# Six more groups of zero products on TensorE early in a macaron MoE and Mamba kernel

**Trace summary.** One profiled execution on the slowest core, in us unless ns is written; L12 is line 12 of the kernel. 1 busy time (PEld: TensorE's weight loads), 2 busy tenths in 40 slices (PEclk: granted clock), 3 DMA queues, 4 the chain that ended last, 5 costly groups with the idle time before them and its releaser, 6 DMA issues.

```text
span 279.5 us, 4524 instructions; the slowest of 8 cores (275.2 to 279.5 us)
## 1 busy us (share of the span) xinstructions
PE 238.1 (85%) x1398; PEld 192.3 (69%) x1398; DVE 178.4 (64%) x474; ACT 160.0 (57%) x324; POOL 138.0 (49%) x124
## 2 busy tenths in 40 slices
PE   7599999934727749979989999993999999999995
PEld 5598887823304306747738899982999898879994
DVE  1566547446998889999997356344397354865331
ACT  3457566997569862978745534454634467334450
POOL 2007453959726586249720535462227606470562
PEclk9759999995895986999999999999599999999999
DMA  3864531272542422244000000000000000000001
GB/s 67 276 170 137 174 114 38 62 243 62 142 129 69 133 111 78 77 108 118 1 1 2 0 2 0 0 4 0 0 2 1 0 2 1 1 2 0 2 1 38
DMA packets 9512, 16.56 MB, mean 59 GB/s; under 512 B 1288, under 2 KB 2832, under 8 KB 9360
## 3 DMA queue, kind: packets, MB, share of 16 engines
q1 hardware_dynamic: 9488, 16.27, 19.7%
HBM read 15.94 MB, written 0.33 MB: 58 GB/s over the span
## 4 chain that ended last, share of the span: by engine, by line
PE 52%; DVE 15%; ACT 14%; issue 10%; DMA 3%; POOL 3%; SPq 1%; ACTq 0%; DVEq 0%; POOLq 0%
PE y L752 15%; PE flow L673 10%; PE flow L674 9%; PE flow L675 9%; DVE decay L1148 7%; ACT decay L975 4%; PE misc L726 3%; DVE scan L1155 3%; DMA x<-x_dram 3%; POOL val L1235 2%; ACT xn L868 1%; PE m_c L689 1%; PE misc L706 1%; ACT L975 1%; DMA bc_sb<-bc_dram 1%
## 5 line engine op out<-in xcount | busy, mean ns | idle before, releaser
L1235 POOL TENSOR_TENSOR val<-val,spread_w 128x512 f32<-128x512 f32 x56 | 71.7, 1290 | 78.2 <-ACT spread_w L890 50.1
L673 PE MATMUL flow<-xt_hi,w_hi 128*128 128x256 f32 x240 | 78.5, 327 | 4.2 <-DVE w_lo L1002 2.7
L674 PE MATMUL flow<-xt_lo,w_hi 128*128 128x256 f32 x240 | 69.7, 290 | 0.0
L675 PE MATMUL flow<-xt_hi,w_lo 128*128 128x256 f32 x240 | 69.5, 290 | 0.0
L752 PE MATMUL y<-val,w_down 128*128 128x256 f32 x240 | 60.9, 383 | 0.8 <-POOL val L1235 0.6
L1084 DVE TENSOR_TENSOR val<-val,flow 128x512 f32<-128x512 f32 x56 | 38.1, 686 | 33.5 <-PE flow L675 22.4
L673 PEld LDWEIGHTS flow<-xt_hi,w_hi 128*128 128x128 f32 x240 | 47.6, 198 | 8.3 <-DVE xt_lo L1025 5.4
L674 PEld LDWEIGHTS flow<-xt_lo,w_hi 128*128 128x128 f32 x240 | 47.7, 199 | 0.6 <-issue 0.2
L752 PEld LDWEIGHTS y<-val,w_down 128*128 128x128 f32 x240 | 42.0, 190 | 8.1 <-POOL val L1235 2.2
L675 PEld LDWEIGHTS flow<-xt_hi,w_lo 128*128 128x128 f32 x240 | 47.4, 198 | 0.0
L898 ACT ACTIVATE val<-flow 128x512 f32<-128x512 f32 x60 | 35.0, 597 | 21.2 <-PE flow L675 13.5
(11 more groups left out here) (150 smaller groups left out, 293.0 us busy)
## 6 DMA issues: line engine op xcount, KB each, us to landing
bc_sb<-bc_dram SPq DMA_DIRECT2D x32, 256.0 KB, 3.4
stage<-split_dram SPq DMA_DIRECT2D x15, 256.0 KB, 4.8
w_down<-down_dram SPq DMA_DIRECT2D x1, 1152.0 KB, 7.9
w_down<-down_dram SPq DMA_DIRECT2D x1, 768.0 KB, 10.3
sel<-sel_dram SPq DMA_DIRECT2D x1, 288.0 KB, 8.4
stage<-split_dram SPq DMA_DIRECT2D x1, 264.0 KB, 5.9
proj<-proj_dram SPq DMA_DIRECT2D x1, 257.5 KB, 3.4
x<-x_dram SPq DMA_DIRECT2D x2, 128.0 KB, 5.0
```

The lines of the kernel that those rows point to most:

```text
L673: nc.tensor.matmul(out, w[0], xs[0], start=True, stop=False)
L674: nc.tensor.matmul(out, w[0], xs[1], start=False, stop=False)
L675: return nc.tensor.matmul(out, w[1], xs[0], start=False, stop=True)
L1235: tt(v, v, spread_of(s), ALU.mult).then_inc(cb_pool, 1)
```

**Old kernel.**

| | us |
|---|---|
| time, median of 3 runs | 282.53 (281.77 to 303.14) |
| the profiled execution's own time | 281.25 |
| its span, core 2 (the slowest) | 279.5 |
| spans of cores 0 to 7 | 275.2, 277.6, 279.5, 278.4, 277.8, 278.3, 279.3, 278.3 |
| granted TensorE clock of cores 0 to 7 | 0.938, 0.945, 0.927, 0.926, 0.932, 0.933, 0.933, 0.926 |
| busy on core 2: PE, DVE, ACT, POOL | 238.1, 178.4, 160.0, 138.0 |
| share of PE in the chain that ended last | 52% |

**Reference program.**

```python
x = L0_attn_x
x = x + 0.5 * _L0_ffn_ref(_layernorm(x), Wr, W1, W2, W3)         # top 2 of 8 experts, hidden 192
x = x + _L0_attn_ref(_layernorm(x), W_in, ...)                   # Mamba: 256 channels, 16 states
x = x + 0.5 * _L0_ffn_ref(_layernorm(x), Wr, W1, W2, W3)
x = x + 0.5 * _L1_ffn_ref(_layernorm(x), router_w, ...)          # top 2 of 8 and a shared expert, hidden 256
x = x + _L1_attn_ref(_layernorm(x), Wq, bq, ...)                 # products and a cumulative sum in Fourier space
x = x + 0.5 * _L1_ffn_ref(_layernorm(x), router_w, ...)

# _L0_ffn_ref: every expert is computed for every token and weighted by comb
h = jnp.einsum('nc,ech->neh', xf, W1)
g = jnp.einsum('nc,ech->neh', xf, W3)
y = jnp.einsum('neh,ehc->nec', jax.nn.silu(h) * g, W2)
out = jnp.einsum('nec,ne->nc', y, comb)
```

**Patch.** WARM_STEPS goes from 14 to 20, and PLAN places the twenty steps. The first six stay ahead of the first norm's transposes. Five new ones stand between those transposes (place 11 of the new order) and the first up product (23); one more stands with the one that was already between the second norm's transposes (32) and the second pair's up product (40). The other rows of PLAN are numbered anew, since all steps share one numbering. A group is unchanged:

```diff
-WARM_STEPS, WARM_PRODUCTS = 14, 5
+WARM_STEPS, WARM_PRODUCTS = 20, 5
 PLAN = {
-    "prep0": (0, 46, 1, 3, 12, 11, 10, 16, 28, 21, 35, 41, 38),
-    "prep1": (17, 44, 20, 23, 19, 29, 27, 32, 84, 39, 80, 89, 97),
+    "prep0": (3, 25, 6, 8, 11, 12, 15, 24, 36, 29, 43, 51, 53),
+    "prep1": (21, 5, 28, 30, 32, 38, 42, 44, 90, 50, 93, 104, 106),
...
-    "warm": (2, 4, 5, 6, 8, 9, 26, 40, 55, 111, 134, 181, 202, 211),
+    "warm": (0, 1, 2, 4, 7, 9, 13, 14, 16, 18, 20, 33, 39, 49, 63, 121, 140, 182, 206, 207),
...
-    "pairs": (13, 31, 18, 37, 52, 66, 30, 34, 43, 48, 57, 73, 33, 47, 51, 62, 64, 79, 58, 65, 61, 67, 69, 88,
+    "pairs": (23, 41, 27, 48, 61, 74, 40, 45, 52, 58, 68, 87, 46, 54, 57, 69, 76, 92, 65, 75, 72, 78, 85, 100,
...
```

More of the change, by code:

```diff
@@ L61 @@
 XT_SETS = 4
-WARM_STEPS, WARM_PRODUCTS = 14, 5
+WARM_STEPS, WARM_PRODUCTS = 20, 5
 PLAN = {
[29 rows of a table removed]
[L96 to L99, removed]
-    "warm": (2, 4, 5, 6, 8, 9, 26, 40, 55, 111, 134, 181, 202, 211),
-    "spread": (45, 49, 53, 59, 60, 63, 68, 78, 74, 86, 81, 90, 95, 98, 113, 127, 147, 146, 149, 152, 151, 154,
[6 rows of a table removed]
-    "pairs": (13, 31, 18, 37, 52, 66, 30, 34, 43, 48, 57, 73, 33, 47, 51, 62, 64, 79, 58, 65, 61, 67, 69, 88,
[21 rows of a table removed]
[29 rows of a table added]
+    "split": (22, 10, 19, 35, 17, 31, 37, 26, 34, 60, 47, 55, 71, 64, 67, 86, 77, 82, 95, 84, 88, 117, 103,
+        114, 149, 142, 146, 178, 144, 173, 201, 174, 185, 254, 184, 205, 210, 217, 216, 225,
+        242, 268, 292, 294),
+    "setup": (170, 500, 506, 508, 515, 518),
+    "warm": (0, 1, 2, 4, 7, 9, 13, 14, 16, 18, 20, 33, 39, 49, 63, 121, 140, 182, 206, 207),
+    "spread": (56, 59, 62, 66, 70, 73, 79, 81, 91, 94, 96, 98, 109, 112, 126, 128, 152, 154, 156, 159, 161,
[6 rows of a table added]
+    "pairs": (23, 41, 27, 48, 61, 74, 40, 45, 52, 58, 68, 87, 46, 54, 57, 69, 76, 92, 65, 75, 72, 78, 85, 100,
[21 rows of a table added]
 }
```

**Estimate beforehand.** At the start TensorE was taken to be bound first by waiting for data, then by its lowered clock. 3.24 us gained less 0.1 to 0.3 paid, about 3 us, took 282.5 to 279.5 us, range 277.2 to 281.9.

**Outcome.** Faster: a run takes 0.52% less time than it did.

The changed kernel takes 281.29 us (median of 18 runs, 279.93 to 286.17), the kernel before 282.56 us (18 runs beside them): a ratio of 0.9948, with a 95% interval of 0.9926 to 0.997. That is 1.3 to 1.5 us won, where about 3 us were forecast.

The account below looks back on a forecast made before the run.

Parts of the forecast that it names:

- The pause sets off the fall; filling it keeps the clock up: At the start, TensorE pays for its first pause with a lower clock; busy through it, the fall stays away or is short.
- What the groups cost: Before the first up product: five groups take 2.75 us, making it about 0.1 us late on core 2, 1.1 on core 0.
- one for xt_lo: Ahead of the second pair: the sixth group was claimed to fill a wait for xt_lo.
- Sum for the slowest core: 3.24 gained: From the start to the first state decay: 3.24 us gained from the clock, 0.1 to 0.3 paid, so about 3 us.
- cap: At the kernel's end: other cores have shorter falls to win back and now set the end, so not more than 3 us.
- An early microsecond reaches the end: From the start to the end: the about 3 us are all on the chain, since the state stage starts that much sooner.

Follow-up runs that it names:

- the kernel with the moved load: The changed kernel with one 256 KB load of weights moved in SyncE's order, behind the B and C loads that follow the write: 284.8 us, ratio 1.0038.

**Why the gain came and was less than half as large as forecast.**

The main cause of the outcome: the five groups of zero products keep TensorE busy through its first pause, the clock no longer falls there, and the typical core reaches its first state decay about 1.1 us sooner (median over eight cores 57.33 us before, 56.23 us after), most of which arrives at the end. The forecast had taken the loss of the core that had fallen for longest, 3.24 us, for the loss that sets the time. With the five groups alone the ratio to the kernel before was 0.9965 (0.9936 to 0.9994), with the sixth group alone 0.9989 (0.9949 to 1.0029), with all six 0.9948 (0.9926 to 0.997).

- **The pause sets off the fall; filling it keeps the clock up.** Right. Before, the granted clock stood at 0.50 in part of the stretch from 9 to 22 us on seven of eight cores; after, it is 1.00 on all eight up to 45 us. With the five groups taken out again seven of eight cores fell again. Two limits show. Not every pause brings a fall: a core that stood idle for 2.98 us there kept its clock beside one that fell after 1.70 us. And the groups guard only the first pause: in six executions of kernels with the five groups, 3 of 48 cores fell all the same, each around the next pause, ahead of the second norm's transposes (1.31 to 1.78 us there).
- **What the groups cost.** Right in size, 2.89 us for twenty-five products against 2.75 us forecast; a price in time does not show. The prediction expected the first up product 0.1 us later on core 2 and 1.1 us on core 0, and it came 0.24 and 0.76 us later. But behind the groups TensorE still waited 0.48 and 0.17 us for w_lo: the first weight chunk was late in this execution (ScalarE begins to split it at 7.84 in place of 7.61 us on core 2, and at 7.56 in place of 6.16 us on core 0). Of core 0's 0.76 us, 0.30 us was left at the second norm's transposes (12.37 against 12.07 us). The sixth group fills a wait, but one for ScalarE's val (0.34 us on core 0 with the five groups alone) and not one for xt_lo: from those transposes to the product behind that wait 2.91 us pass with it and without it.
- **"Sum for the slowest core: 3.24 gained", about 3 us, 279.5 us.** This is the step that failed, by its size. The 3.24 us were measured between core 0, which did not fall, and core 2, which fell for longest: 0.57 of full clock between 10 and 22 us, where five of the other cores had 0.72 to 0.75 and one 0.86. For core 2 the sum held: 59.37 to 55.88 us at the first decay, 279.5 to 276.5 us at the end. But the time is that of the slowest of eight cores, and core 6 had ended at 279.3 us with a fall of usual length. It had 1.58 us to win at the first decay, and ended at 279.4 us in the execution profiled after. The prediction did say that the other cores had shorter falls and now set the end, but it took that for a cap and not for the size. The size that counts is that of the usual fall: 1.1 us by the median of eight cores before and after, 1.3 us by a core that stayed at full clock beside seven that fell, and 1.7 us between the median cores of the kernels with the five groups alone and with the sixth alone, whose first up products start at nearly the same time (9.86 and 9.80 us at the median core). The 1.1 us is the smallest of these, as the first up product there started later after than before (9.75 against 9.46 us).
- **An early microsecond reaches the end.** Right in the main for a core: six groups more than the five alone, put behind the second norm's transposes (one of them, the sixth, fills a wait), moved the median core's first decay by 2.83 us and its end by 2.49 us. The slowest core moved by 1.93 us; behind the first decay the cores differ by more than the falls did: 219.9 to 221.5 us before, 220.6 to 223.2 us after.
- **Was more won, and given back?** In small part, as far as the times show. The change brings something that the prediction had not seen: its added instructions move a 16 KB instruction transfer beside the first span's 32 KB write of B and C, which then takes 3.2 to 3.8 us in place of 1.6 to 2.1. With as many columns of zero products in as few instructions as before the change, no core's write there took over 2.0 us, against five cores over 3 us for the changed kernel run beside it; but the ratios to the kernel before were 0.995 (0.9922 to 0.9978) and 0.9955 (0.992 to 0.999), 0.14 us apart, and the averages of the slowest core's span 0.6 us apart. Even the whole of 0.6 us would not fill the gap to 3 us.

The Trainium skill has a warning near the step that failed. Its page "TensorE: Matmul & The Clock Gate", Part 1, says of the start of a kernel that the number of products that run at the low clock varies from run to run of the same kernel, and that a model should not be fitted to one count. The traces show the like for this later fall: in one execution of the kernel before, the eight cores ran with 1.00 to 0.57 of full clock over the same 12 us, and the changed kernel had no fall in one profiled execution and one in another (core 0, with 0.57 between 15 and 18 us).

What stays open: what a late write is worth. The stretch behind the first decay is 1 us longer at the median core in the execution profiled after, and it goes with the late writes: from the first decay to the end the median core took 221.8 us in both profiled executions of the changed kernel (six and five late writes), 221.25 us with the five groups alone (two), and 220.55 to 221.15 us in the four kernels without a late write. On single cores, too, it is 221.9 us at the median of 13 with a late write and 220.9 us at the median of 43 without, the kernel with the moved load left out. That this is no steady loss is argued from averages over many runs, in which the median core gains 0.9 to 1.3 us with the five groups in the kernel (277.40 to 277.66 us against 278.58 to 278.89), near to what the first decay moved; how often the write is late in runs that were not profiled is not known. Open too is a longer kind of run: in 17 of the 58 runs of the kernel before that stand beside the experiments one or two cores end at 282.7 to 284.3 us with a mean granted clock of 0.922, against one of 54 runs of the changed kernel, the five groups alone and the changed kernel with the old number of instructions. None of these runs was profiled, so that a longer early fall is behind it is not shown.

**What to carry to other kernels.**

Where a time is that of the slowest of several cores, size a gain by what the typical core and the second slowest have to win, not by the distance between the best and the worst core of one execution. Read the suspected loss on every core first: a table of the clock and of one marker behind the loss takes two views and shows whether the slowest core is an exception. Zero products are worth their place where a pause before real work lets the clock fall and the engine is the limit behind it; look at the next pause too, since the fall can come there.

**What was not expected of the hardware.**

A transfer of 16 KB on an instruction queue within 2 us of the issue of a 32 KB write went with a landing after 3.2 to 3.8 us in place of 1.6 to 2.1 us, and a change in the number of one engine's instructions was enough to bring it there or take it away (five cores of eight against none). On five of the six cores with a late write in the changed kernel GpSimd's first state product then stood waiting for B and C, 3.32 to 5.28 us in place of 2.97. GpSimd's timeline of the changed kernel, cores 3 (late) and 2 (not late):

```profile
58.13 2.48 POOL L1244 TENSOR_TENSOR scan<-dtu,bc_sb 128x512 f32<-128x512 f32 x2 [5.28 <-DMA bc_sb<-bc_dram]
...
55.45 2.48 POOL L1244 TENSOR_TENSOR scan<-dtu,bc_sb 128x512 f32<-128x512 f32 x2 [2.97 <-DVE dtu L1140]
```

The Trainium skill, page "Runtime: NRT & Kernel Launch", section "Instruction fetch mechanics", says that an engine's instructions are refilled in blocks of 16 KiB over a DMA queue of its own, at a cost that is mostly hidden. The size agrees with the 0.02 MB of the queue's line. What showed here was a late landing of a small write beside the transfer.
